# A second PSUM bank for W in a four-layer graph kernel: ScalarE's blocks read a copy of their own

## Chip, core and metric

The kernel runs on one core of a Trainium2 chip. The metric is the device time of one execution in microseconds (us). The engines are TensorE (PE in the rows, PEld for its weight loads), VectorE (DVE), ScalarE (ACT), GpSimd (POOL) and SyncE (SP).

## What is computed

Four pre-normalised graph layers with residuals run on x of 64 batches x 256 nodes x 128 features. Layer 0, the dear one, scores every pair of nodes:

```python
s1 = einsum('bkf,ef->bke', x, W1); s2 = einsum('bkf,ef->bke', x, W2)
pre = s1[:, :, None, :] + s2[:, None, :, :] + b_lin      # 256 x 256 x 256 per batch
e = einsum('bije,e->bij', where(pre >= 0, pre, 0.2 * pre), a) + bias
out = sigmoid(softmax(e, axis=2) @ x)
```

Layer 1 is an edge-gated aggregation with ELU, layer 2 one attention with tanh-bounded logits, layer 3 five steps of a gated recurrent update over the adjacency matrix.

## The kernel before

Batches go in pairs, 32 turns. A turn has two halves of 64 lots, lots 0 to 63 for the first batch of the pair and 64 to 127 for the second. A lot is one row of four groups of nodes and one of two chunks of features: eight blocks of 128 x 256 numbers. A block is max(U[node], W) over all neighbours, where W is the negated projection of the neighbours, so that the leaky ReLU's nonlinear part is a max; its linear part comes as one matmul at the head of a half (line 987). Three engines make the blocks of a lot into a ring of eight places: VectorE the first (lines 596 and 601, one to six blocks an instruction, W read from the PSUM bank W0 or W1), GpSimd the middle ones (line 491, W read from SBUF), ScalarE the last (line 798, Relu of W in SBUF with a bias of U_minus). TensorE then takes the lot with eight matmul records into the score bank S0 or S1 (line 995) and frees the place.

Each engine walks the same 128 lots in program order. Everything else hangs at a lot by tables of numbers: POST (softmax, attention and residual of the half before), PRE (norm, transpose, projection and evacuation for the half to come), LN1, L1, LN2, L2 and L3 for the other layers, which run a turn or two behind. At a lot, an engine first makes its blocks and then does what hangs there; TensorE looks LEAD = 3 lots ahead, so it issues what hangs at lot t behind its lot t - 3. VectorE may hold a few pieces of a lot back and put them between dependent steps (SPARE_BLOCKS, one_piece). Who makes how many blocks in a lot is set by share_blocks: it walks the lots and gives each a triple (VectorE, GpSimd, ScalarE) by a cost for a block on each engine and the costs of the stages of stage_costs, so that the three sums stay level. The half to come is prepared like this: TensorE transposes H0 into the PSUM bank PA, ScalarE copies it (H0T), TensorE projects it into PB (U) and W_bank (W), ScalarE evacuates U with its bias and W into SBUF, VectorE makes U_minus = -U. PA also holds the attention's sums and layer 1's src columns (the last four columns), PB the transposed probabilities.

The names the prediction uses: mT, tr, tz, cand are ScalarE's steps of layer 3; rh, diff, gated, h3T VectorE's; selfT and X2 are VectorE's steps of layer 1.

Of the kernel before, what the change touches and what calls it, by code (L numbers as in the profile page):

```python
# [75 lines left out]

VECTOR_BLOCK, VECTOR_START, SCALAR_BLOCK, POOL_BLOCK = 2.67, 0.69, 3.57, 4.5
LARGEST = 3.4028234e38


def stage_costs():
# [7 lines left out]
    for h in range(2):  # L89
        half = h * LOTS_B  # L90
        put(vector, POST[h], half, score=7, transpose=1.5, residual=3.4)
        put(scalar, POST[h], half, exp=10, copy=4.8, tanh=5)
        put(vector, PRE[h], half, stats=5.5, evacuate=0.6)
        put(scalar, PRE[h], half, norm=5, copy=2.6, evacuate=12)
        put(pool, PRE[h], half, stats=20)
# [15 lines left out]
def share_blocks():  # L111


    vector, scalar, pool = stage_costs()
    shares, v, s, q = [], 0.0, 0.0, 0.0
    for t in range(LOTS):
        def ends(share):
            d, g, a = share
            return sorted((v + VECTOR_START * (1 + d % 2) + d * VECTOR_BLOCK, q + g * POOL_BLOCK, s + a * SCALAR_BLOCK), reverse=True)
# [12 lines left out]
def spare_blocks():  # L132
# [46 lines left out]
def gnn_stack(nc, x, adj, L0_b, L0_a, L1_Wi, L1_bi, L1_We, L1_be, L1_Wn, L1_bn, L1_Wm, L1_bm, L2_q, L2_k, L2_v,  # L179
# [36 lines left out]
    with ExitStack() as ctx:  # L216
# [18 lines left out]
        a_window = sb("a_window", [P, EC, 2 * ROWS - 1])  # L235
        b0_col = sb("b0_col", [P, EC])
        AT_minus = sb("AT_minus", [P, N])
        a_wide = sb("a_wide", [P, EC, P])
# [107 lines left out]
        pre_shift, h0_ready, h0T_psum, h0T_ready = (sem(n) for n in "pre_shift h0_ready h0T_psum h0T_ready".split())  # L346
        uw_psum, u_ready, w_ready, u_minus_ready = (sem(n) for n in "uw_psum u_ready w_ready u_minus_ready".split())

# [178 lines left out]
        def _(dve):  # L527
# [5 lines left out]
            def setup_layer0():  # L533
# [138 lines left out]
            def layer1(t, turn):  # L672
# [6 lines left out]
                if t == L1["edge_copy"]:  # L679
                    dve.wait_ge(edge_psum, pair)  # L680
                    dve.tensor_scalar(src_bias[:], PA[:, SRC_COLS], be[:], 0.5, ALU.add, ALU.mult).then_inc(src_ready, 1)
                if t == L1["mask"]:
# [76 lines left out]
            setup_layer0()  # L759
            pre(PRE[1]["evacuate"], 0, 1)  # L760

# [22 lines left out]
        def _(act):  # L784
            def blocks(turn, t):
# [5 lines left out]
                if p == 0:  # L791

                    act.wait_ge(u_minus_ready, turn.at(2, y + 1))
                    act.wait_ge(w_ready, turn.at(2, y + 1))
                for n in range(BLOCKS - SHARES[t][2], BLOCKS):
                    g, half = group_half(n)
                    i = node(t, n)
                    last = act.activation(ring[:, place, g, half * N:(half + 1) * N], W[:, y, c], ACT.Relu,  # L798
                                          bias=U_minus[:, y, c, i:i + 1])
                last.then_inc(by_act[place], 1)  # L800

            def pre(p, y, value):
# [5 lines left out]
                if p == PRE[1 - y]["copy"]:  # L808
                    act.wait_ge(h0T_psum, value)
                    act.activation(H0T[:, y], PA[:, 0:N], ACT.Copy).then_inc(h0T_ready, 1)  # L810
                if p == PRE[1 - y]["evacuate"]:
                    act.wait_ge(uw_psum, value)
                    for c in range(EC):
                        last = act.activation(U[:, y, c], PB[:, c * N:(c + 1) * N], ACT.Identity, bias=b0_col[:, c:c + 1])  # L814
                    last.then_inc(u_ready, 1)
                    act.activation(W[:, y], W_bank[y][:].rearrange("p (c n) -> p c n", c=EC), ACT.Copy).then_inc(w_ready, 1)

            def post(p, y, value):
# [6 lines left out]
                if p == POST[1 - y]["copy"]:  # L825
                    act.wait_ge(probT_psum, value)
                    act.activation(probT[:], PB[:].rearrange("p (r i) -> p r i", r=NB), ACT.Copy).then_inc(probT_ready, 1)
                if p == POST[1 - y]["tanh"]:
                    act.wait_ge(attn_psum, value)
                    act.wait_ge(half_inv_ready, value)  # L830
                    for r in range(NB):
                        last = act.activation(tanh0[:, r], PA[:, r * P:(r + 1) * P], ACT.Tanh, scale=half_inv[:, r:r + 1])
                    last.then_inc(tanh0_ready, 1)
# [107 lines left out]
        def _(pe):  # L941
# [56 lines left out]

            def pre(p, y, value, bank_read=None):
                if p == PRE[1 - y]["transpose"]:  # L1000
                    pe.wait_ge(h0_ready, value)
                    for r in range(NB):
                        last = pe.transpose(PA[:, r * P:(r + 1) * P], H0[:, y, r], ident[:])
                    last.then_inc(h0T_psum, 1)
                if p == PRE[1 - y]["project"]:
                    pe.wait_ge(h0T_ready, value)
                    if bank_read is not None:

                        pe.wait_ge(*bank_read)
                    for j, bank_ in enumerate((PB, W_bank[y])):  # L1010
                        for c in range(EC):
# [3 lines left out]
            def post(p, y, value):  # L1015
                if p == POST[1 - y]["transpose"]:
                    pe.wait_ge(prob_ready, value)
                    for j in range(NB):
                        for i in range(NB):
                            last = pe.transpose(PB[:, j * N + i * P:j * N + (i + 1) * P], prob[:, i, j * P:(j + 1) * P], ident[:])  # L1020
                    last.then_inc(probT_psum, 1)
                if p == POST[1 - y]["aggregate"]:
                    pe.wait_ge(probT_ready, value)
                    for i in range(NB):
                        for j in range(NB):
                            last = mm(PA[:, i * P:(i + 1) * P], probT[:, j, i * P:(i + 1) * P], H0[:, y, j], j == 0, j == NB - 1)
                    last.then_inc(attn_psum, 1)
# [7 lines left out]
            def layer1(t, turn):  # L1035
# [8 lines left out]
                if t == L1["edge_terms"]:  # L1044
# [3 lines left out]
                    for n in range(4):  # L1048
                        mm(PA[:, SRC_COLS.start + n:SRC_COLS.start + n + 1], xhT[:, n * P:(n + 1) * P], We[:, 0:1])
                    for n in range(4):  # L1050
# [97 lines left out]
            def body(turn):  # L1148
                for t in range(LOTS):
# [12 lines left out]
                    if turn.has_main and (y == 0 or turn.pre_next):  # L1162
                        pre(p, 1 - y, turn.at(2, y + 2), (x3_ready if y else recvT_ready, turn.at(1, 0)) if turn.has_l12 else None)
                    if turn.has_l12:
# [29 lines left out]
```

## Time and profile before

| | |
|---|---|
| median of 3 runs | 5806.69 us (5804.33 to 5818.76) |
| profiled execution, its own time | 5805.18 us |
| its span, first to last instruction | 5803.3 us |
| busy: TensorE / ScalarE / GpSimd / VectorE | 97% / 91% / 86% / 86% |
| TensorE's granted clock, mean | 0.994 |

Busy shares are of the span; a busy TensorE is not TensorE at its peak, as the ends of matmuls are modelled. A granted clock of 1.0 is the 2.4 GHz level. A wait is the idle time of an engine just before an instruction, put down to what ended it. GpSimd's spans are rough.

### The profile page before, as it was taken

The page shows a single profiled execution, that of the slowest core. Times are in us where ns is not written, and L with a number is a line of the kernel's source. Part 1 is how long each engine was busy: PE and PEld are TensorE (multiplying, and loading weights), DVE is VectorE, ACT ScalarE, POOL GpSimd, SP SyncE. Part 2 cuts the span into 40 slices and gives each one's busy share as a digit, 9 for nine tenths or more (in the row PEclk, how much of TensorE's full clock was granted, in tenths as well). Part 3 has the DMA queues.
Part 4 walks back from the last instruction along what each step waited for, and adds up shares of the span by engine and source line. Part 5 has one row for each costly group of instructions (what it writes and reads, how often), then busy time and mean ns, then how long its engine had stood idle before and what let it go on. Part 6 is the DMA issues. An engine that isn't in the chain of part 4 may idle for free.

```text
span 5803.3 us, 127250 instructions
## 1 busy us (share of the span) xinstructions
PE 5645.7 (97%) x40844; PEld 2229.1 (38%) x40844; DVE 4974.7 (86%) x9389; ACT 5268.6 (91%) x12857; POOL 4982.9 (86%) x10246
## 2 busy tenths in 40 slices
PE   8999999999999999999999999999999999999997
PEld 2333333333334333333333333333433333333334
DVE  8888988888888888888898888888888888888883
ACT  8999999999999999999998999999999999999993
POOL 8988988889888888888898888988888888889880
PEclk9999999999999999999999999999999999999999
DMA  0000000000000000000000000000000000000000
GB/s 14 5 3 7 7 8 4 6 7 7 8 6 3 7 7 8 6 3 7 7 7 8 2 7 7 7 8 6 3 7 7 8 6 3 7 7 7 7 5 6
DMA packets 44539, 37.19 MB, mean 6 GB/s; under 512 B 4736, under 2 KB 39552, under 8 KB 43648
## 3 DMA queue, kind: packets, MB, share of 16 engines
q1 hardware_dynamic: 43648, 26.56, 1.5%
q8 instruction: 406, 6.65, 0.5%
q14 instruction: 485, 3.97, 0.2%
HBM read 9.77 MB, written 8.39 MB: 3 GB/s over the span
## 4 chain that ended last, share of the span: by engine, by line
PE 83%; ACT 9%; issue 3%; DVE 3%; POOL 2%; DMA 0%; SPq 0%; POOLq 0%; DVEq 0%; ACTq 0%
PE S L995 52%; PE R L943 13%; ACT ring L798 6%; PE W L943 5%; PE S L943 4%; PE R L1132 2%; PE PA L943 2%; POOL ring L491 1%; PE R L1140 1%; DVE ring L601 1%; PE PB L943 1%; ACT h L840 1%; PE S L987 1%; PE PB L1020 1%; ACT prob L822 0%
## 5 line engine op out<-in xcount | busy, mean ns | idle before, releaser
L491 POOL TENSOR_SCALAR ring<-W,U 128x256 f32<-128x256 f32 x9536 | 4673.8, 509 | 212.8 <-PE S L995 169.3
L798 ACT ACTIVATE ring<-W,U_minus 128x256 f32<-128x256 f32 x10336 | 4239.7, 505 | 0.1
L995 PE MATMUL S<-ring,a_window 128*32 128x512 f32 x32768 | 3732.2, 596 | 52.7 <-DVE ring L601 18.7
L601 DVE TENSOR_TENSOR ring<-U,W 128x512 f32<-128x512 f32 (+1 forms) x3808 | 3187.1, 861 | 3.8 <-PE S L995 3.7
L995 PEld LDWEIGHTS S<-ring,a_window 128*32 128x32 f32 x32768 | 1028.8, 110 | 2464.8 <-issue 2361.9
L596 DVE TENSOR_TENSOR ring<-U,W 128x256 f32<-128x256 f32 x2592 | 1040.4, 407 | 0.0
L462 POOL TENSOR_TENSOR minus_mean<-mv,minus_one 128x4 f32<-128x4 f32 (+1 forms) x160 | 31.5, 197 | 506.8 <-DVE mv L661 469.7
L943 PE MATMUL R<-mT,W 128*128 128x512 f32 (+1 forms) x640 | 332.8, 602 | 2.1 <-ACT mT L902 2.1
L943 PE MATMUL R<-AT,h 128*128 128x256 f32 x1260 | 308.3, 388 | 2.7 <-ACT h L914 2.1
L734 DVE SCALAR_TENSOR_TENSOR rh<-tr,h3T 128x512 f32<-128x512 f32 (+1 forms) x165 | 146.3, 887 | 188.1 <-ACT tr L905 187.8
L738 DVE TENSOR_TENSOR diff<-cand,h3T 128x512 f32<-128x512 f32 (+1 forms) x165 | 192.6, 1167 | 110.3 <-ACT cand L911 110.3
L902 ACT ACTIVATE mT<-R 128x512 f32<-128x512 f32 (+1 forms) x160 | 94.5, 591 | 184.4 <-PE R L943 184.4
L943 PEld LDWEIGHTS R<-AT,h 128*128 128x128 f32 x1260 | 228.9, 192 | 79.0 <-issue 48.6
L943 PEld LDWEIGHTS R<-mT,W 128*128 128x128 f32 x640 | 111.8, 190 | 155.1 <-issue 149.6
L1132 PE MATMUL R<-mT,W 128*128 128x512 f32 (+1 forms) x320 | 165.3, 598 | 0.4 <-ACT tr L905 0.3
L943 PE MATMUL R<-rh,turned 128*128 128x512 f32 (+1 forms) x320 | 161.4, 586 | 0.2 <-DVE rh L734 0.2
L943 PE MATMUL R<-h3T,turned 128*128 128x512 f32 (+1 forms) x320 | 161.3, 586 | 0.0
L465 POOL TENSOR_TENSOR rstd<-var,minus_half 128x4 f32<-128x4 f32 (+1 forms) x160 | 142.8, 892 | 12.5
L908 ACT ACTIVATE tz<-R,bias 128x512 f32<-128x512 f32 (+1 forms) x160 | 108.6, 678 | 44.6 <-PE R L1132 44.5
L690 DVE TENSOR_TENSOR selfT<-xhT,S 128x512 f32<-128x512 f32 x32 | 22.0, 687 | 129.6 <-PE S L943 129.6
L987 PE MATMUL S<-H0T,lin_w 128*128 128x512 f32 x128 | 75.8, 676 | 56.0 <-issue 56.0
L627 DVE TENSOR_SCALAR U_minus<-U 128x512 f32<-128x512 f32 x64 | 33.1, 517 | 107.5 <-ACT U L814 107.5
(173 smaller groups left out, 4070.4 us busy)
## 6 DMA issues: line engine op xcount, KB each, us to landing
X<-in_x SPq DMA_DIRECT2D x64, 128.0 KB, 2.1
X_held<-X SPq DMA_DIRECT2D x32, 256.0 KB, 3.0
out<-OUT SPq DMA_DIRECT2D x64, 128.0 KB, 1.9
raw<-in_L_gnn_w_w SPq DMA_DIRECT2D x3, 128.0 KB, 2.3
A<-in_adj SPq DMA_DIRECT2D x1, 256.0 KB, 2.8
Wn<-in_L_gnn_Wn SPq DMA_DIRECT2D x1, 128.0 KB, 2.5
Wm<-in_L_gnn_Wm SPq DMA_DIRECT2D x1, 128.0 KB, 2.6
rawu<-in_L_gnn_u_w SPq DMA_DIRECT2D x2, 64.0 KB, 2.2
```

The costliest lines, as they stand in the source:

```text
L465: gp.tensor_tensor(rstd_, eps_var, minus_half[:, 0:width], ALU.pow).then_inc(sem_rstd, 1)
L491: last = gp.tensor_scalar(ring[:, place, g, half * N:(half + 1) * N], W[:, y, c], LARGEST, U[:, y, c, i:i + 1], ALU.min, ALU.max)
L596: piece = dve.tensor_tensor(ring[:, place, g, half * N:(half + 1) * N], U[:, y, c, i:i + 1].to_broadcast([P, N]), w, ALU.max)
L601: piece = dve.tensor_tensor(ring[:, place, g:g + groups].rearrange("p g (h j) -> p g h j", h=NB), u.unsqueeze(3).to_broadcast([P, groups, ...
L734: dve.scalar_tensor_tensor(rh[:, cols_], tr[:, cols_], 1.0, h3T[:, cols_], ALU.add, ALU.mult).then_inc(rh_ready, 1)
L738: dve.tensor_tensor(diff[:, cols_], cand[:, cols_], h3T[:, cols_], ALU.subtract).then_inc(diff_ready, 1)
L798: last = act.activation(ring[:, place, g, half * N:(half + 1) * N], W[:, y, c], ACT.Relu, bias=U_minus[:, y, c, i:i + 1])
L908: act.activation(tz[:, cols_], gates[:, cols_], ACT.Tanh, bias=bias3[:, 0:1], scale=0.5).then_inc(tz_ready, 1)
L943: return pe.matmul(dst, lhsT, rhs, start=start, stop=stop)
L987: pe.matmul(S[y][:].rearrange("p (r j) -> p r j", r=NB), lin_w[:], H0T[:, y].unsqueeze(1).to_broadcast([P, NB, N]), start=True, stop=False ...
L995: last = pe.matmul(S[y][g * ROWS:(g + 1) * ROWS, :], a_window[:, c, ROWS - 1 - row:2 * ROWS - 1 - row], ring[:, place, g], start=False, st ...
L1132: pe.matmul(gates[:, cols_], W345[:, 0], mT[:, cols_], start=False, stop=True, skip_group_check=True).then_inc(z_psum, 1)
```

## The change

Banks PA and PB become V0 and V1 (V by the half's number). V of a half holds, one after the other, the transposed H0, the projection U, then a copy of W that ScalarE makes PSUM to PSUM and from which its blocks read, and after the half the transposed probabilities and the attention's sums. U_minus moves from VectorE to ScalarE, which makes it from the bank with a negated bias. VectorE's blocks keep W0 and W1, GpSimd's the SBUF copy. A half's blocks now wait for w_ready, which comes with the copy into V. TensorE gets one wait more, for src_ready, ahead of the transposes at lot 46 (behind its lot 43). The planner gets other numbers: a start cost of 2.2 for each lot of GpSimd, dearer norm, copy and evacuation on ScalarE, no evacuation on VectorE. By these numbers the 1024 blocks of a turn go (VectorE, GpSimd, ScalarE) 435, 253, 336 in place of 403, 298, 323. VectorE's spare place at the score step goes.

```diff
-VECTOR_BLOCK, VECTOR_START, SCALAR_BLOCK, POOL_BLOCK = 2.67, 0.69, 3.57, 4.5
+VECTOR_BLOCK, VECTOR_START, SCALAR_BLOCK, POOL_BLOCK, POOL_START = 2.67, 0.69, 3.57, 4.5, 2.2
...
-        put(scalar, PRE[h], half, norm=5, copy=2.6, evacuate=12)
+        put(scalar, PRE[h], half, norm=7.7, copy=3.6, evacuate=24)
...
-        q += g * POOL_BLOCK + pool[t]
+        q += POOL_START + g * POOL_BLOCK + pool[t]
...
-        for at in (POST[h]["score"], POST[h]["transpose"], PRE[h]["stats"]):
+        for at in (POST[h]["transpose"], PRE[h]["stats"]):
...
-        PA, PB = bank("PA"), bank("PB")
+        W_scalar = side = [bank("V0"), bank("V1")]
...
-                if p == PRE[1 - y]["evacuate"]:
-                    dve.wait_ge(u_ready, value)
-                    dve.tensor_scalar(U_minus[:, y], U[:, y], -1.0, None, ALU.mult).then_inc(u_minus_ready, 1)
...
-                    act.wait_ge(u_minus_ready, turn.at(2, y + 1))
                     act.wait_ge(w_ready, turn.at(2, y + 1))
...
-                    last = act.activation(ring[:, place, g, half * N:(half + 1) * N], W[:, y, c], ACT.Relu,
+                    last = act.activation(ring[:, place, g, half * N:(half + 1) * N], W_scalar[y][:, c * N:(c + 1) * N], ACT.Relu,
...
                     for c in range(EC):
-                        last = act.activation(U[:, y, c], PB[:, c * N:(c + 1) * N], ACT.Identity, bias=b0_col[:, c:c + 1])
+                        last = act.activation(U[:, y, c], side[y][:, c * N:(c + 1) * N], ACT.Identity, bias=b0_col[:, c:c + 1])
                     last.then_inc(u_ready, 1)
-                    act.activation(W[:, y], W_bank[y][:].rearrange("p (c n) -> p c n", c=EC), ACT.Copy).then_inc(w_ready, 1)
+                    for c in range(EC):
+                        act.activation(U_minus[:, y, c], side[y][:, c * N:(c + 1) * N], ACT.Identity, bias=minus_b0[:, c:c + 1], scale=-1.0)
+                    act.activation(W[:, y], W_bank[y][:].rearrange("p (c n) -> p c n", c=EC), ACT.Copy).then_inc(u_evacuated, 1)
+                    act.wait_ge(u_evacuated, value)
+                    act.activation(W_scalar[y][:], W_bank[y][:], ACT.Copy).then_inc(w_ready, 1)
...
                 if p == PRE[1 - y]["transpose"]:
+                    if src_read is not None:
+                        pe.wait_ge(*src_read)
                     pe.wait_ge(h0_ready, value)
```

On ScalarE, at the end of a turn's first half (lots 60 to 65), before:

```order
L902 ACTIVATE mT<-R0 128x512
L798 ACTIVATE ring<-W,U_minus 128x256 x3
L814 ACTIVATE U<-PB,b0_col 128x256 x2
L816 ACTIVATE W<-W1 128x512
L798 ACTIVATE ring<-W,U_minus 128x256 x5
L206 REGISTER_ALU
L798 ACTIVATE ring<-W,U_minus 128x256 x6
L840 ACTIVATE h2<-X2,shift,rstd 128x128 x4
L905 ACTIVATE tr<-R1,bias3 128x512
```

and after:

```order
L902 ACTIVATE mT<-R0 128x512
L794 ACTIVATE ring<-V0,U_minus 128x256 x2
L810 ACTIVATE U<-V1,b0_col 128x256 x2
L813 ACTIVATE U_minus<-V1,minus_b0 128x256 x2
L814 ACTIVATE W<-W1 128x512
L816 ACTIVATE V1<-W1 128x512
L794 ACTIVATE ring<-V0,U_minus 128x256 x4
L206 REGISTER_ALU
L794 ACTIVATE ring<-V1,U_minus 128x256 x6
L840 ACTIVATE h2<-X2,shift,rstd 128x128 x4
L905 ACTIVATE tr<-R1,bias3 128x512
```

Three instructions came in behind U, and two blocks fewer stand between mT and tr.

On VectorE at the same place (lots 60 to 64), before:

```order
L696 TENSOR_TENSOR X2<-S1,X1_shifted 128x512
L601 TENSOR_TENSOR ring<-U,W0 128x512
L627 TENSOR_SCALAR U_minus<-U 128x512
L601 TENSOR_TENSOR ring<-U,W0 128x512
L654 BN_STATS st<-X2 128x6 x4
L601 TENSOR_TENSOR ring<-U,W0 128x512
L659 MEMSET wait_carrier 128x1
L661 BN_AGGR mv<-st 128x2 x4
L601 TENSOR_TENSOR ring<-U,W0 128x512
L596 TENSOR_TENSOR ring<-U,W0 128x256
L206 REGISTER_ALU
L601 TENSOR_TENSOR ring<-U,W1 128x1024
```

and after:

```order
L694 TENSOR_TENSOR X2<-S1,X1_shifted 128x512
L603 TENSOR_TENSOR ring<-U,W0 128x512
L598 TENSOR_TENSOR ring<-U,W0 128x256
L603 TENSOR_TENSOR ring<-U,W0 128x512
L652 BN_STATS st<-X2 128x6 x4
L603 TENSOR_TENSOR ring<-U,W0 128x512
L657 MEMSET wait_carrier 128x1
L659 BN_AGGR mv<-st 128x2 x4
L603 TENSOR_TENSOR ring<-U,W0 128x1024
L206 REGISTER_ALU
L603 TENSOR_TENSOR ring<-U,W1 128x1024 x4
```

U_minus is gone, and the lots around it have larger pieces.

On VectorE at lot 51 (selfT, diff and the held pieces), before:

```order
L596 TENSOR_TENSOR ring<-U,W0 128x256 x2
L690 TENSOR_TENSOR selfT<-xhT,S1 128x512
L738 TENSOR_TENSOR diff<-cand,h3T 128x512
L596 TENSOR_TENSOR ring<-U,W0 128x256
L742 SCALAR_TENSOR_TENSOR gated<-tz,diff 128x512
L596 TENSOR_TENSOR ring<-U,W0 128x256
L746 SCALAR_TENSOR_TENSOR h3T<-gated,h3T 128x512
```

and after:

```order
L598 TENSOR_TENSOR ring<-U,W0 128x256
L688 TENSOR_TENSOR selfT<-xhT,S1 128x512
L736 TENSOR_TENSOR diff<-cand,h3T 128x512
L598 TENSOR_TENSOR ring<-U,W0 128x256
L740 SCALAR_TENSOR_TENSOR gated<-tz,diff 128x512
L603 TENSOR_TENSOR ring<-U,W0 128x512
L744 SCALAR_TENSOR_TENSOR h3T<-gated,h3T 128x512
```

The last piece of the lot, behind gated, has two blocks in place of one.

## Rows read from the trace of the kernel before

**Rows 1.** The page, part 1: busy us, share of the span, instructions.

```profile
PE 5645.7 (97%) x40844; PEld 2229.1 (38%) x40844; DVE 4974.7 (86%) x9389; ACT 5268.6 (91%) x12857; POOL 4982.9 (86%) x10246
```

**Rows 2.** Windows: PE, PEld, DVE, ACT, POOL busy, granted clock; first and fifth turn.

```profile
14.00:157.00 143.00, 130.67 (x1077) 34.75 (x1078) 130.57 (x236) 137.08 (x346) 139.05 (x309) 1.00 0.01 4
833.50:1011.90 178.40, 175.18 (x1279) 69.52 (x1282) 155.21 (x292) 164.36 (x402) 156.29 (x321) 1.00 0.02 6
```

**Rows 3.** Timeline of TensorE: start, length, instruction, [idle before and its end].

```profile
113.15 1.97 PE L995 MATMUL S<-ring,a_window 128*32 128x512 f32 x16 [0.29 <-POOL ring L491]
115.41 1.06 PE L995 MATMUL S<-ring,a_window 128*32 128x512 f32 x8 [0.29 <-POOL ring L491]
...
1904.30 8.79 PE L995 MATMUL S<-ring,a_window 128*32 128x512 f32 x80
...
2019.83 1.06 PE L995 MATMUL S<-ring,a_window 128*32 128x512 f32 x8 [0.78 <-DVE ring L601]
```

**Rows 4.** Groups by line: count | busy us, mean ns | idle before.

```profile
L491 POOL TENSOR_SCALAR ring<-W,U 128x256 f32<-128x256 f32 x9536 | 4673.8, 509 | 212.8 <-PE S L995 169.3 <-issue 35.9 <-ACT W L816 7.6
L798 ACT ACTIVATE ring<-W,U_minus 128x256 f32<-128x256 f32 x10336 | 4239.7, 505 | 0.1
L995 PE MATMUL S<-ring,a_window 128*32 128x512 f32 x32768 | 3732.2, 596 | 52.7 <-DVE ring L601 18.7 <-POOL ring L491 15.8 <-issue 14.9
...
L814 ACT ACTIVATE U<-PB,b_col 128x256 f32<-128x256 f32 x128 | 52.5, 462 | 3.9 <-PE W L943 3.9
...
L816 ACT ACTIVATE W<-W 128x512 f32<-128x512 f32 x64 | 37.9, 593 | 0.0
...
L627 DVE TENSOR_SCALAR U_minus<-U 128x512 f32<-128x512 f32 x64 | 33.1, 517 | 107.5 <-ACT U L814 107.5
```

**Rows 5.** TensorE's waits from 300 to 5655 us: total, times, longest.

```profile
PE S L987 <- issue: 56.0, 28, 2.3
PE S L995 <- DVE ring L601: 15.9, 24, 0.8
...
PE S L995 <- POOL ring L491: 3.5, 6, 1.6
```

**Rows 6.** TensorE's waits in the first 300 us.

```profile
PE S L995 <- POOL ring L491: 12.3, 29, 1.6
...
PE S L995 <- DVE ring L601: 2.8, 3, 1.6
```

**Rows 7.** Timeline of ScalarE at the end of a first half.

```profile
1997.82 0.60 ACT L902 ACTIVATE mT<-R 128x512 f32<-128x512 f32 x1 [3.49 <-PE R L943]
...
1999.51 0.82 ACT L814 ACTIVATE U<-PB,b_col 128x256 f32<-128x256 f32 x2
...
2000.70 4.50 ACT L798 ACTIVATE ring<-W,U_minus 128x256 f32<-128x256 f32 x11
```

**Rows 8.** VectorE's block pieces by size, whole kernel.

```profile
L601 DVE TENSOR_TENSOR ring<-U,W 128x512 f32<-128x512 f32 x2464 | 1643.5, 672 | 3.7 <-PE S L995 3.7
L601 DVE TENSOR_TENSOR ring<-U,W 128x1024 f32<-128x1024 f32 x1344 | 1585.2, 1207 | 0.0
L596 DVE TENSOR_TENSOR ring<-U,W 128x256 f32<-128x256 f32 x2592 | 1040.4, 407 | 0.0
```

**Rows 9.** Timeline of VectorE around lots 51 and 60 to 73 of a turn.

```profile
1982.63 1.02 DVE L738 TENSOR_TENSOR diff<-cand,h3T 128x512 f32<-128x512 f32 x1
...
1984.51 0.41 DVE L596 TENSOR_TENSOR ring<-U,W 128x256 f32<-128x256 f32 x1
...
2000.36 0.43 DVE L627 TENSOR_SCALAR U_minus<-U 128x512 f32<-128x512 f32 x1 [2.99 <-ACT U L814]
...
2008.95 1.27 DVE L601 TENSOR_TENSOR ring<-U,W 128x512 f32<-128x512 f32 x2
...
2015.13 3.09 DVE L738 TENSOR_TENSOR diff<-cand,h3T 128x512 f32<-128x512 f32 x1 [0.36 <-ACT cand L911]
```

**Rows 10.** The chain that ended last, in order of time: lots 47 to 51.

```profile
1981.99 4.43 PE S L995 x40
```

More of the change, by code:

```diff
@@ L346, in gnn_stack @@
         pre_shift, h0_ready, h0T_psum, h0T_ready = (sem(n) for n in "pre_shift h0_ready h0T_psum h0T_ready".split())
-        uw_psum, u_ready, w_ready, u_minus_ready = (sem(n) for n in "uw_psum u_ready w_ready u_minus_ready".split())
+        uw_psum, u_ready, w_ready, u_evacuated = (sem(n) for n in "uw_psum u_ready w_ready u_evacuated".split())
         max_ready, prob_ready = sem("max_ready"), sem("prob_ready")
@@ L538, in setup_layer0 @@
                 dve.wait_ge(pe_const, 1)
+                dve.tensor_scalar(minus_b0[:], b0_col[:], -1.0, None, ALU.mult)
                 dve.tensor_scalar(AT_minus[:], R0[:, N:2 * N], -1.0, None, ALU.mult)
@@ L680, in layer1 @@
                     dve.wait_ge(edge_psum, pair)
-                    dve.tensor_scalar(src_bias[:], PA[:, SRC_COLS], be[:], 0.5, ALU.add, ALU.mult).then_inc(src_ready, 1)
+                    dve.tensor_scalar(src_bias[:], side[1][:, SRC_COLS], be[:], 0.5, ALU.add, ALU.mult).then_inc(src_ready, 1)
                 if t == L1["mask"]:
@@ L831, in post @@
                     for r in range(NB):
-                        last = act.activation(tanh0[:, r], PA[:, r * P:(r + 1) * P], ACT.Tanh, scale=half_inv[:, r:r + 1])
+                        last = act.activation(tanh0[:, r], side[y][:, r * P:(r + 1) * P], ACT.Tanh, scale=half_inv[:, r:r + 1])
                     last.then_inc(tanh0_ready, 1)
@@ L997, in lot, with pre @@
                 last.then_inc(freed[place], 1)
-            def pre(p, y, value, bank_read=None):
+            def pre(p, y, value, bank_read=None, src_read=None):
                 if p == PRE[1 - y]["transpose"]:
+                    if src_read is not None:
+                        pe.wait_ge(*src_read)
                     pe.wait_ge(h0_ready, value)
                     for r in range(NB):
-                        last = pe.transpose(PA[:, r * P:(r + 1) * P], H0[:, y, r], ident[:])
+                        last = pe.transpose(side[y][:, r * P:(r + 1) * P], H0[:, y, r], ident[:])
                     last.then_inc(h0T_psum, 1)
@@ L1009, in pre @@
                         pe.wait_ge(*bank_read)
-                    for j, bank_ in enumerate((PB, W_bank[y])):
+                    for j, bank_ in enumerate((side[y], W_bank[y])):
                         for c in range(EC):
@@ L1048, in layer1 @@
                     for n in range(4):
-                        mm(PA[:, SRC_COLS.start + n:SRC_COLS.start + n + 1], xhT[:, n * P:(n + 1) * P], We[:, 0:1])
+                        mm(side[1][:, SRC_COLS.start + n:SRC_COLS.start + n + 1], xhT[:, n * P:(n + 1) * P], We[:, 0:1])
                     for n in range(4):
@@ L1162, in body @@
                     if turn.has_main and (y == 0 or turn.pre_next):
-                        pre(p, 1 - y, turn.at(2, y + 2), (x3_ready if y else recvT_ready, turn.at(1, 0)) if turn.has_l12 else None)
+                        pre(p, 1 - y, turn.at(2, y + 2), (x3_ready if y else recvT_ready, turn.at(1, 0)) if turn.has_l12 else None,
+                            (src_ready, turn.at(1, 0)) if turn.has_l12 and y == 0 else None)
                     if turn.has_l12:
```

14 lines of the change are left out of this document (7 added, 7 removed).

## The prediction

> **What bounds the kernel now.** I read the busy shares first: TensorE 97%, ScalarE 91%, VectorE and GpSimd 86% [rows 1]. A share is an average, so next come the windows: in a steady turn of 178.4 us TensorE is busy for 175.18 at a granted clock of 1.00, the 2.4 GHz level, ScalarE for 164.36, GpSimd for 156.29, VectorE for 155.21 [rows 2]. TensorE busy could still be TensorE slowed by late blocks, so I look at its rate: 80 block matmuls stand back to back in 8.79 us, 0.109 us each [rows 3], and the 32,768 of the kernel cover 3732.2 us, 0.114 each [rows 4]. It runs at its own rate nearly always. What TensorE then waits for, by the waits of the stretch from 300 to 5655 us: 56.0 us at the loop's jump, put down to issue and not to data; 15.9 us for VectorE's blocks; 3.5 us for GpSimd's; for ScalarE's nothing [rows 5]. In the first 300 us (one turn without layers 1 to 3, one without layer 3) it waits 12.3 us for GpSimd's blocks and 2.8 us for VectorE's [rows 6]. So producers have 19.4 + 15.1 = 34.5 us to give back, about 0.6%, whatever they save themselves. A wait costs somewhat more than its entry: from one GpSimd wait to the next two lots take 2.26 us (113.15 to 115.41), where 16 matmuls at 0.109 take 1.74, so the 0.29 listed costs 0.52 [rows 3].
>
> **ScalarE.** A block from the SBUF copy has a step of (4.50 - 0.505) / 10 = 0.3995 us, mean and run of 11 blocks in [rows 4, 7]. No row shows a Relu block read from PSUM. The nearest is U, which has the same shape, a bias per partition and a PSUM source: two take 0.82 us and one 0.462, a step of 0.36 [rows 4, 7]. The bounds are 0.36 and 0.40 (no gain); I take 0.36, the same engine form. The planner's new numbers give ScalarE 336 blocks a turn for 323: 336 x 0.36 = 121.0 us against 323 x 0.3995 = 129.0, so -8.0. Added at each of two preparations: two U_minus (0.72) and the copy into V (0.59), and the wait for its own W copy, which no row prices: between 0 and 0.3 us, I take 0.1. That is 1.4 us each, 2.8 a turn. Net -5 us a turn. None of it shows in the time by itself, as no TensorE wait is for ScalarE.
>
> **VectorE.** It takes 435 blocks for 403. By size the pieces go from 81, 77 and 42 (of one, two, four blocks) to 69, 66, 57 and one of six. Pieces in a row overlap by 2 x 0.672 - 1.27 = 0.074 us [rows 8, 9], so they step 0.333, 0.598 and 1.133 us, a six some 1.67: 120.6 us before, 128.7 after, +8.1. U_minus goes, -2 x 0.52 [rows 4]. +7 us a turn on 155.2 stays under 175. The question is where it lands. VectorE stops for TensorE or ScalarE at a dozen places in a turn, and such a stop swallows lateness from before it; the one at U_minus is 2.99 us long [rows 9]. What counts is extra work between a stop and a lot that TensorE reaches at once. I see two such lots.
>
> Lot 51: selfT, diff, then two held pieces with gated between. The last ends at 1984.51 + 0.41 = 1984.92; TensorE's fifth lot of a run of 40 matmuls from 1981.99 starts near 1985.4 [rows 9, 10]. That is 0.46 us of room, and the new share makes a held piece two blocks: +0.27. The room is enough by 0.1 to 0.2 us; I count nothing.
>
> Lot 73: TensorE waits 0.78 us here [rows 3], and this place makes most of the 24 waits and 15.9 us. VectorE has waited 0.36 us for cand, and its diff then takes 3.09 us [rows 9]. cand ends a ScalarE stretch that begins when TensorE releases mT [rows 7]. There 27 blocks become 25 (3 + 11 + 12 + 1 against 2 + 4 + 6 + 12 + 1): 10.8 us to 9.0, and the preparation adds 1.4. cand comes 0.4 us earlier. VectorE comes in time: it loses the 2.99 stop and the 0.43 of U_minus [rows 9], and gets four more blocks, 1.2 us, between X2 and the end of lot 73. The new stop for w_ready before lot 64 replaces the old one: behind it stand lots 64 on, and TensorE is the only one who waits for those. With U at 1999.51 now [rows 7] and one block fewer ahead of it (3 x 0.3995 against 2 x 0.36), w_ready comes at 1999.0 + 0.72 + 0.72 + 0.6 + 0.6 + 0.1 = 2001.7, 1.4 us behind the start of U_minus at 2000.36, and VectorE has by then done most of lots 62 and 63, which it used to do after it. So the wait gets shorter by some 0.35 us in each turn that has one: -0.35 x 24 = **-8 us**, with bounds of 0 and -15.9.
>
> What diff's 3.09 us becomes no row can tell: at lot 51 the same instruction takes 1.02 [rows 9], so most of it is a hold and not work. By the Trainium skill (SBUF — State Buffer, section "Who interferes with whom") a VectorE instruction with two SBUF inputs contends with GpSimd reading SBUF on one shared port pair, and issue order decides who blocks. By that rule GpSimd's lighter share could shorten the hold, and the sum here would be -15.9 where the row as it stands gives -8.
>
> **GpSimd.** 298 blocks become 253, at 4673.8 / 9536 = 0.49 us each [rows 4]: -22 us a turn. Its waits in TensorE's list (12.3 and 3.5 us, 35 of them) should go; as listed they are worth 15.8 us, and at 0.22 more for each, 23; I take the middle, 19. In the first turn VectorE takes over part: it is busy for 130.57 of 143 us there [rows 2], +7 makes 137.6, just under GpSimd's 139.05, and TensorE already waits for it in the first 60 us. I take +7 back. The first preparation lies on the path, +1.4. Together **-11 us**, with bounds of +8 (all waits change owner) and -23.
>
> **TensorE.** The same matmuls into other banks. The wait for src_ready before lot 43's transposes costs nothing: VectorE writes src_bias in its lot 42, and TensorE cannot start lot 43 before VectorE has finished it; behind it on the queue stand only the transposes and lot 44.
>
> **Sum.** Against the profiled execution, 5805.2 us: -8 - 11 = **5786**; the median of the runs, 5806.7, lies 1.5 us above the profiled one.
>
> **Rivals.** (1) The hold at lot 73 shrinks: all 15.9 us at lot 73 go and the first turns give their 15.8 as listed and 23 with refill, less 8: 5805 - 15.9 - 15 = 5774. For it: GpSimd has a seventh fewer blocks. Against: the hold is nearly the same in every turn. (2) A PSUM source is no faster for a Relu block. Then 25 x 0.3995 + 1.4 puts cand 0.6 us later, x 30 turns = +18, less 11: 5812. Against: U's step. (3) Slower: the hold of lot 73 also falls on lot 51, where the room is now some 0.15 us. A hold of 3.09 for 1.02 makes TensorE wait 1.9 us a turn: +57 over 30 turns, less 19: 5843. It decides the sign from 0.8 us of extra hold in that lot (0.15 of room and 19 / 30), and reaches +0.3% from 1.4. For it: where the hold falls depends on how far GpSimd has come, and that moves in every lot. Against: VectorE needs the port no more often there than now. (4) The change moves load but waits only change owner: 5800 to 5810. For it: VectorE gains what GpSimd loses, and TensorE's 175 us remain. (5) TensorE is not the bound. Then the time follows ScalarE, the next busiest: -5.2 x 32 = -166, 5639. TensorE's list, which has no wait for ScalarE, speaks against it [rows 3, 5]. The Trainium skill (Perfetto Trace Analysis, section "Identifying the Most-Contended Engine") holds that matmul busy share is no good measure, as matmuls are pipelined; by that rule this rival would weigh more. The trace, with its step of 0.109 us against a mean of 0.114, doesn't bear that out here.
>
> **Numbers.** Forecast 0.50, rival 1 0.12, 2 0.10, 3 0.10, 4 0.15, 5 0.03. A measurement of this kernel can tell about 0.3% (17 us) from no change, so faster means under 5789. The forecast's own spread (5772 to 5800) lies 0.30 below that line and 0.20 above. Faster: 0.30 + 0.12 + 0.03 = 0.45. Within: 0.20 + 0.07 of rival 2 + 0.15 = 0.42. Slower: 0.10 + 0.03 = 0.13. The range runs from 5764, where 34.5 us of waits and part of their refill are gone, to 5824, rival 2 with lot 51 late by 0.4 us a turn as well; rivals 3 and 5 are left out.
>
> **What would show it.** A ring step of 0.36 us on ScalarE; VectorE busy near 162 us in a steady turn, ScalarE 159, GpSimd 134; no U_minus row on VectorE; TensorE's waits for GpSimd gone from the first 320 us; waits for VectorE at lot 73 fewer or shorter than 0.4 us, none at lot 51. Wrong if waits for VectorE exceed 16 us in the steady turns, if the ring step stays at 0.40, or if TensorE's busy time in a turn leaves 175 us.

## The result and the profile after

The changed kernel takes 5784.64 us (median of 7 executions, 5782.73 to 5788.03), the kernel before 5806.69 beside it: 0.9961 of it, 95% interval 0.9950 to 0.9972, 22 us less. The profiled execution took 5785.0 us, its span is 5783.2; before, 5805.2 and 5803.3. One thing must be known to read any later number here: the kernel before has executions of two lengths, near 5803 and near 5783 us, and all seven beside this result were of the longer kind (section on b0 below).

Part 1 of the page, with the columns of [rows 1]:

```profile
PE 5636.8 (97%) x40844; PEld 2225.0 (38%) x40844; DVE 5093.1 (88%) x9102; ACT 5163.4 (89%) x13465; POOL 4269.7 (74%) x8806
```

The load has moved as planned: GpSimd from 4982.9 to 4269.7, ScalarE down a little, VectorE up by 118. TensorE is at 97% still. The windows of [rows 2], first and fifth turn:

```profile
14.00:157.00 143.00, 131.03 (x1094) 36.19 (x1098) 142.24 (x233) 137.43 (x376) 124.39 (x275) 1.00 0.01 3
833.50:1011.90 178.40, 176.47 (x1286) 68.05 (x1278) 159.21 (x285) 160.87 (x421) 133.97 (x275) 0.99 0.02 6
```

The third number after the span is VectorE: in the first turn it is now busy 142.24 of 143 us. It has become the busiest there. TensorE's waits from 300 to 5640 us (compare [rows 5]):

```profile
PE S L987 <- issue: 60.6, 28, 2.4
PE S L995 <- issue: 17.3, 23, 1.1
PE S L995 <- POOL ring L492: 1.7, 2, 0.9
PE S L995 <- DVE ring L598: 0.3, 1, 0.3
PE S L995 <- ACT ring L794: 0.3, 1, 0.3
```

The 24 waits for VectorE, 15.9 us, are gone. The gap at the loop's jump (line 987, where each pass of the hardware loop starts its first matmuls) is 60.6 for 56.0. In the first 300 us (compare [rows 6]) the waits for GpSimd are fewer, and those for VectorE more:

```profile
PE S L995 <- POOL ring L492: 4.4, 5, 1.6
PE S L995 <- DVE ring L598: 4.2, 7, 1.8
PE S L995 <- DVE ring L603: 4.0, 5, 1.4
```

VectorE at lot 73, where [rows 9] have a diff of 3.09 us:

```profile
2004.21 0.41 DVE L598 TENSOR_TENSOR ring<-U,W 128x256 f32<-128x256 f32 x1
2005.51 0.77 DVE L736 TENSOR_TENSOR diff<-cand,h3T 128x512 f32<-128x512 f32 x1 [0.90 <-ACT cand L911]
2006.21 0.41 DVE L598 TENSOR_TENSOR ring<-U,W 128x256 f32<-128x256 f32 x1
```

It waits longer for cand (0.90 for 0.36), and diff is not held. ScalarE's preparation:

```profile
1989.69 0.85 ACT L810 ACTIVATE U<-V,b_col 128x256 f32<-128x256 f32 x2
1990.40 0.87 ACT L813 ACTIVATE U_minus<-V,minus_b 128x256 f32<-128x256 f32 x2
1991.12 0.64 ACT L814 ACTIVATE W<-W 128x512 f32<-128x512 f32 x1
1991.79 0.58 ACT L816 ACTIVATE V<-W 128x512 f32<-128x512 f32 x1
1992.28 3.75 ACT L794 ACTIVATE ring<-V,U_minus 128x256 f32<-128x256 f32 x10
```

Ten blocks from PSUM take 3.75 us with one of some 0.5 at the end: a step of 0.36 us. Over the whole trace the starts of neighbouring blocks lie 0.356 us apart in the median, and 0.399 in the trace before.

**Where the 20.1 us of the two spans went**, by the start of each turn's first block matmul and the end of the last lot: start 14.4 to 15.7, +1.3. First two turns 143.47 to 139.71 and 151.06 to 147.95, -6.9. From the third turn to the end of the last lot 5353.2 to 5334.3, -18.9; of this, lots 72 to 80 give -20.9 over the 30 turns, and the jump and what is near it cost 2. From there to the end of the span 141.2 to 145.5, +4.3. The windows of that last stretch, before and after:

```profile
5662.10:5803.30 141.20, 97.72 (x378) 65.77 (x378) 44.50 (x114) 53.55 (x112) 7.74 (x15) 0.90 0.02 6
5637.70:5783.20 145.50, 101.64 (x379) 68.22 (x378) 44.50 (x114) 53.55 (x112) 8.26 (x16) 0.87 0.02 6
```

VectorE and ScalarE work as long in both; TensorE is busy 3.9 us longer, at a granted clock of 0.87 in place of 0.90.

### The profile page after: what moved, and what is told of

The parts are those of the page before. It is cut to its first block, busy times and chain, and to the rows that moved or that the text cites. A ratio compares the mean times of both kernels' runs of the same rounds, so it can differ in the third digit from the quotient of the medians.

```text
span 5783.2 us, 126103 instructions
## 1 busy us (share of the span) xinstructions
PE 5636.8 (97%) x40844; PEld 2225.0 (38%) x40844; DVE 5093.1 (88%) x9102; ACT 5163.4 (89%) x13465; POOL 4269.7 (74%) x8806
## 4 chain that ended last, share of the span: by engine, by line
PE 92%; DVE 4%; ACT 2%; issue 2%; POOL 0%; DMA 0%; SPq 0%; POOLq 0%; DVEq 0%; ACTq 0%
PE S L995 59%; PE R L943 15%; PE W L943 5%; PE S L943 4%; PE V L943 3%; DVE ring L603 3%; PE R L1134 2%; PE R L1142 1%; PE S L987 1%; ACT ring L794 1%; PE V L1022 1%; DVE ring L598 1%; PE V L1005 0%; PE W L1034 0%; PE S L1034 0%
## 5 line engine op out<-in xcount | busy, mean ns | idle before, releaser
L492 POOL TENSOR_SCALAR ring<-W,U 128x256 f32<-128x256 f32 x8096 | 3944.6, 506 | 705.5 <-PE S L995 622.0
L794 ACT ACTIVATE ring<-V,U_minus 128x256 f32<-128x256 f32 x10752 | 4101.1, 598 | 33.3 <-issue 32.1
L603 DVE TENSOR_TENSOR ring<-U,W 128x512 f32<-128x512 f32 (+1 forms) x3968 | 3556.2, 928 | 35.8 <-ACT V L816 28.8
L598 DVE TENSOR_TENSOR ring<-U,W 128x256 f32<-128x256 f32 x2208 | 894.3, 408 | 0.0
L732 DVE SCALAR_TENSOR_TENSOR rh<-tr,h3T 128x512 f32<-128x512 f32 (+1 forms) x165 | 131.9, 800 | 174.5 <-ACT tr L905 172.1
L736 DVE TENSOR_TENSOR diff<-cand,h3T 128x512 f32<-128x512 f32 (+1 forms) x165 | 116.6, 707 | 123.2 <-ACT cand L911 123.1
L987 PE MATMUL S<-H0T,lin_w 128*128 128x512 f32 x128 | 74.3, 663 | 60.6 <-issue 60.6
L911 ACT ACTIVATE cand<-R,bias 128x512 f32<-128x512 f32 (+1 forms) x160 | 121.5, 759 | 1.3 <-PE R L943 1.3
```

The costliest lines, as they stand in the source:

```text
L492: last = gp.tensor_scalar(ring[:, place, g, half * N:(half + 1) * N], W[:, y, c], LARGEST, U[:, y, c, i:i + 1], ALU.min, ALU.max)
L598: piece = dve.tensor_tensor(ring[:, place, g, half * N:(half + 1) * N], U[:, y, c, i:i + 1].to_broadcast([P, N]), w, ALU.max)
L603: piece = dve.tensor_tensor(ring[:, place, g:g + groups].rearrange("p g (h j) -> p g h j", h=NB), u.unsqueeze(3).to_broadcast([P, groups, ...
L732: dve.scalar_tensor_tensor(rh[:, cols_], tr[:, cols_], 1.0, h3T[:, cols_], ALU.add, ALU.mult).then_inc(rh_ready, 1)
L911: act.activation(cand[:, cols_], messages[:, cols_], ACT.Tanh, bias=bias3[:, 2:3]).then_inc(cand_ready, 1)
L987: pe.matmul(S[y][:].rearrange("p (r j) -> p r j", r=NB), lin_w[:], H0T[:, y].unsqueeze(1).to_broadcast([P, NB, N]), start=True, stop=False ...
```

## Experiments

Times of one group were taken beside the same runs of the kernel before: e1 to e4 beside 5785.68 us (10 executions, 5780 to 5790), b0, a0, e5 and e6 beside 5803.45 (15, of which 14 lie between 5798 and 5807), e7 to e10 beside 5784.38 (24, 22 of them between 5779 and 5787). The theories changed on the way: A and B are about the hold of diff, C and D about the loop's jump, H about the port. A steady turn was cut into pieces of eight lots, from one block matmul's start to the next, and averaged over 26 turns. All pieces but these are equal within 0.05 us in all kernels (e3 has another, lots 24 to 40). The last column is the time from the third turn to the end of the last lot in which TensorE's granted clock was 0.50, its 1.2 GHz level:

```
             lots    lots 120   lead of the slowest   gap at L987   first two   profiled    1.2 GHz
             72-80   to 8       at lot 127 (us)       28 turns      turns       run (us)      (us)
before       13.40   20.14      1.10 VectorE          56.0          294.5       5805.2           34.1
b0           12.73   19.99      1.05 VectorE          56.8          295.4       5782.0           20.5
changed      12.73   20.31      1.07 VectorE          60.6          287.7       5785.0           23.9
a0           12.74   20.00      1.07 VectorE          56.2          286.8       5777.5           13.7
e1           12.73   19.33      1.60 VectorE          41.4          293.0       5760.7            0.0
e2           12.74   20.60      0.53 VectorE          69.2          300.2       5806.0           47.8
e3           12.73   20.19      1.07 VectorE          61.2          301.6       5834.7           51.2
e4           12.76   19.23      1.60 VectorE          39.5          295.3       5759.6            0.0
e5           12.73   19.18      2.33 ScalarE          35.9          295.0       5756.5            0.0
e6           12.74   19.33      2.36 ScalarE          39.9          287.3       5753.3            3.4
e7           12.77   19.90      1.27 VectorE          51.8          295.6       5780.4           13.7
e8           12.73   19.51      2.33 ScalarE          42.8          286.9       5759.0            0.0
e9           12.75   19.56      1.60 VectorE          44.6          295.3       5771.6            0.0
e10          12.74   19.43      1.80 VectorE          41.7          296.9       5765.4            0.0
```

A lead is the time from the end of an engine's last block of a lot to TensorE's first matmul of that lot, the median over the turns.

Of the 61 stretches at that level, 57 stand right behind the jump, where TensorE has just been idle. One such stretch of the kernel before, and the one after it:

```profile
488.04:491.45 3.41, 3.41 (x11) 0.66 (x14) 3.41 (x11) 3.41 (x10) 3.31 (x7) 0.50 0.00 0
491.45:494.80 3.35, 3.35 (x36) 1.92 (x32) 3.35 (x8) 3.35 (x12) 3.35 (x9) 1.00 0.02 5
```

TensorE has 11 matmuls in the first and 36 in the second. Over all fourteen profiles, lots 120 to 8 without the gap itself take 18.53 us in the mean at the 57 jumps with such a stretch and 17.90 at the 335 without: 0.6 us each, 10 of them in the kernel before. The seven traces with the shortest gaps (35.9 to 44.6 us) have one stretch between them. So a shorter gap is worth more than its entry in TensorE's list; that the shorter gap is what keeps the clock up was not tried by itself.

### e1: the banks without the shares

```diff
-        put(scalar, PRE[h], half, norm=7.7, copy=3.6, evacuate=24)
+        put(scalar, PRE[h], half, norm=5, copy=2.6, evacuate=12)
...
-        q += POOL_START + g * POOL_BLOCK + pool[t]
+        q += g * POOL_BLOCK + pool[t]
...
-        for at in (POST[h]["transpose"], PRE[h]["stats"]):
+        for at in (POST[h]["score"], POST[h]["transpose"], PRE[h]["stats"]):
```

> The changed kernel with the planner's numbers and the spare lots of the kernel before: 403/298/323 blocks a turn for VectorE, GpSimd and ScalarE, banks, copy V and U_minus on ScalarE as changed. Theory A (the hold of diff at lot 73 comes from GpSimd's unbroken run of blocks, so it needs the new shares to go): diff stays at 2.6 to 3.1 us there, only cand comes earlier, the 15.9 us of waits for VectorE become about 8, GpSimd's 12.3 and 3.5 us stay: 5795 to 5800. Theory B (what counted is that VectorE lost its U_minus stop and that cand comes earlier): diff near 0.8 us, no wait for VectorE after 300 us, GpSimd's waits stay: 5787 to 5791.

Measured 5760.73 us, ratio 0.9958 (0.9944 to 0.9972). Faster than both theories said, and neither explains it: the kernel before beside it was, by its length, not held at lot 73 either. The gain lies at the loop's jump, 41.4 us for b0's 56.8, and in the clock behind it.

### e2: the shares without the banks

```diff
-        put(scalar, PRE[h], half, norm=5, copy=2.6, evacuate=12)
+        put(scalar, PRE[h], half, norm=7.7, copy=3.6, evacuate=24)
...
-        q += g * POOL_BLOCK + pool[t]
+        q += POOL_START + g * POOL_BLOCK + pool[t]
```

> The kernel before with nothing but the changed kernel's planner numbers and spare lots: 435/253/336 blocks, ScalarE reads W in SBUF, VectorE still makes U_minus. Theory A: GpSimd idles ahead of lot 74, diff falls to 0.7 to 0.8 us, most of the 15.9 us at lot 73 and of the GpSimd waits go, less some us where ScalarE's 13 more blocks at 0.40 us make cand later: 5783 to 5792. Theory B: the stop at U_minus stays and cand is later, so lot 73 waits 16 us or more, and only the first turns gain: 5797 to 5812.

The spare place at the score step goes too, as in the changed kernel. Measured 5806.27, ratio 1.0039 (1.0025 to 1.0052): 21 us longer. No hold at lot 73, yet the jump's gap is 69.2 us, and the first two turns take 4.8 us more than b0's. The shares by themselves cost time.

### e3: ScalarE's blocks from SBUF

```diff
-last = act.activation(ring[:, place, g, half * N:(half + 1) * N], W_scalar[y][:, c * N:(c + 1) * N], ACT.Relu,
+last = act.activation(ring[:, place, g, half * N:(half + 1) * N], W[:, y, c], ACT.Relu,
```

> The changed kernel, but ScalarE's Relu blocks read the SBUF copy W again; the copy into V is still made. ScalarE's step is then 0.40 us for 0.36, 336 x 0.04 = 13.4 us more a turn on 160.9, so 174.3, just under TensorE's 175.4. If TensorE stays the bound and ScalarE has slack nearly everywhere: within 5 us of the changed kernel, 5783 to 5790. If cand at lot 73 is what sets the end there (the prediction's step): cand 1 us later, inside VectorE's lead of 1.7 us, so still no wait: same range. If the faster source is what the change lives from: ScalarE paces whole stretches, waits for it appear in TensorE's list, 5800 to 5840.

Measured 5834.22, ratio 1.0081 (1.0068 to 1.0095). Against a0, the same kernel otherwise, the span is 57.4 us longer: 14.8 in the first two turns, some 35 in lots 24 to 40 (9.47 for 8.50 and 14.10 for 13.98 in the mean, over 30 turns), 9 at the jump and behind it (5 of them its gap). TensorE's list:

```profile
PE S L987 <- issue: 61.2, 28, 2.7
PE S L995 <- DVE ring L598: 24.6, 16, 2.1
```

The waits are not for ScalarE but for VectorE, in the 16 turns in which diff was held at lot 29 for 2.2 to 2.7 us. So the hold can sit in another lot, as rival 3 feared, here with ScalarE's step at 0.399 us.

### e4 and e9: U_minus alone

```diff
-dve.tensor_scalar(U_minus[:, y], U[:, y], -1.0, None, ALU.mult).then_inc(u_minus_ready, 1)
...
+for c in range(EC):
+    last = act.activation(U_minus[:, y, c], PB[:, c * N:(c + 1) * N], ACT.Identity, bias=minus_b0[:, c:c + 1], scale=-1.0)
+last.then_inc(u_minus_ready, 1)
```

> The kernel before with one thing changed: ScalarE makes U_minus from the bank (two activations, 0.72 us) and VectorE's stop for it is gone; shares, banks and the source of ScalarE's blocks as before. By the prediction's step (cand sets when diff can start): cand 0.7 us later at lot 73, the wait there grows from 0.5 to about 1 us, in 30 turns: 5815 to 5825. Theory B (the stop was the cause): VectorE reaches lot 73 early, the wait goes: 5788 to 5795. Theory A (the hold is GpSimd's): diff is still held 2.6 to 3.1 us, 5805 to 5825.

Measured 5764.99, ratio 0.9966 (0.9953 to 0.9978): nearly all of e1's gain, and from the jump again (39.5 us).

> The kernel of the run e4_u_minus_on_scalar again, beside the kernel before where that is held at lot 73. If U_minus alone moves diff away from the hold: no execution near 5780 to 5790, all near 5762, ratio 0.993. If the hold is a matter of the execution and not of this edit: some executions near 5780, 19 us above the others. In both, VectorE's lead at lot 127 is 1.6 us for 1.1 and the gap at the loop's jump near 40 us for 56.

Measured 5771.66, ratio 0.9980 (0.9970 to 0.9989), ten executions between 5768 and 5774. No held one among them, but the kernel before had next to none beside it either, so whether U_minus alone avoids the hold stays open. The lead of 1.60 us at lot 127 came again; the gap is 44.6 us where near 40 was expected, with a loop branch of 3.67 us in the mean for e4's 3.49, and the time is 10 us above the 5762 expected.

### b0 and a0: both kernels again

> The kernel before, profiled beside the experiments. If the wait at lot 73 belongs to the kernel: TensorE's list again has near 24 waits for VectorE of 0.6 to 0.8 us, lots 72 to 80 take 13.40 us in a turn, and the span from lot 120 to the next lot 0 plus lots 0 to 8 is 20.1 us. If the hold of diff comes and goes from run to run: lots 72 to 80 take 12.73 us here, and 0.67 x 28 = 19 us of the time go with it.

The profiled execution took 5782.0 us, nine others 5797 to 5808. Its list has no wait for VectorE, and diff at lot 73 is short:

```profile
2011.76 0.70 DVE L738 TENSOR_TENSOR diff<-cand,h3T 128x512 f32<-128x512 f32 x1 [0.34 <-ACT cand L911]
```

So the hold belongs to an execution, not to the kernel: in one trace of it 24 turns of 30 are held at lot 73, in the other none, and lots 72 to 80 differ by 20.9 us in all, which is the distance between the two lengths.

> The changed kernel, profiled beside the experiments. Theory C (TensorE's loop jump is a branch of 3.6 us that starts when the last block of lot 127 is there, and VectorE's lead at lot 127 says how much of it is hidden): VectorE's lead there is again 1.07 us and the gap before the first matmuls of a turn near 2.2 us, 60 us in all. Theory D (the gap is a matter of the chip on the day): the gap differs from 60.6 us by more than 10 while the lead is the same.

Measured 5776.83 us (4 executions, 5773 to 5778), ratio 0.9953 (0.9937 to 0.9968). The lead is 1.07 us again and the gap 56.2 for 60.6; theory C stands, within 10 us. None of the changed kernel's eleven executions lies 19 us above the others.

### e5, e6 and e10: a longer lead at the last lot

What the jump waits for is seen in the records of TensorE's own sequencer (min/median/max of one, in ns), before and after:

```profile
L211 PEldq COMPARE_BRANCH  x29: 83/3530/3885, 483.7 to 5485.3; - x29
```

```profile
L211 PEldq COMPARE_BRANCH  x29: 83/3768/3925, 476.1 to 5462.1; - x29
```

The loop's branch takes 3.3 to 3.9 us (29 of them, the last is not taken: 83 ns). It starts 0.17 us after VectorE's last block of lot 127 in the ten traces with a lead of 0.53 to 1.60 us, although TensorE still has matmuls to run for 1.4 to 2.5 us. The first block matmul of the next turn follows 5.2 to 5.4 us behind that block (5.30 before, 5.39 changed, 5.17 in e1, 5.32 in e2). The gap is thus what is left of the branch when TensorE runs dry, and VectorE's lead hides the rest. The Trainium skill (Runtime: NRT & Kernel Launch, section "Instruction fetch mechanics") says that a taken branch whose target is not in the small window of loaded instructions has to fetch it first, and the engine stalls. The trace agrees: in each of the 392 taken branches of the fourteen profiles one packet of 16,384 bytes starts on the instruction queue (q8) 0.94 to 1.62 us after the branch does and takes 0.88 to 1.89 us, and the branch ends 1.23 to 1.91 us after it has landed. The fourteen branches not taken have none.

```diff
+SHARES[124], SHARES[127] = (2, 4, 2), (2, 3, 3)
```

This line behind SHARES is added to e1 (e5) and to the kernel before (e10), and this one to the changed kernel (e6):

```diff
+SHARES[123], SHARES[126], SHARES[127] = (2, 3, 3), (4, 3, 1), (2, 4, 2)
```

> The banks with the old shares (the run e1_banks_old_shares) and three blocks of VectorE's moved to GpSimd close ahead of the loop's end: lot 124 as 2, 4, 2 and lot 127 as 2, 3, 3. Theory C: VectorE's lead at lot 127 grows from 1.60 to about 2.4 us, GpSimd's falls from 3.82 to about 2.3, so the branch starts 0.7 us earlier and the gap falls from 41 to about 21 us: 20 us faster than e1_banks_old_shares, ratio to before near 0.992. Theory D, or a branch that waits for TensorE's own end: no change from e1_banks_old_shares, 0.9958.

Measured 5756.13, ratio 0.9919 (0.9906 to 0.9933). VectorE's lead is as expected, but the gap fell from 41.4 to 35.9 only, not to 21: theory C has no limit, and there is one.

> The changed kernel with five blocks of VectorE's moved to GpSimd in the last lots: 123 as 2, 3, 3, lot 126 as 4, 3, 1 and lot 127 as 2, 4, 2. Theory C: VectorE's lead at lot 127 goes from 1.07 to about 2.4 us, GpSimd's from 4.62 to about 2.2, ScalarE's stays 2.36; the branch starts 1.1 us earlier, the gap falls from 60 to about 30 us: 30 us faster than the changed kernel, ratio to before near 0.991. Theory D: no change from the changed kernel.

Measured 5751.51, ratio 0.9911 (0.9896 to 0.9926), 25 us below a0 beside it: 16 by the list at the jump, where the gap is 39.9 us and not the 30 expected, 4 in the last stretch, the rest mostly in the clock behind the jump and in one held diff of a0. It beats both kernels. One jump of it, and one of the changed kernel:

```profile
1896.34 1.12 PE L988 MATMUL S<-H0T,lin_w 128*128 128x512 f32 x2 [1.12 <-issue]
```

```profile
1905.94 1.12 PE L987 MATMUL S<-H0T,lin_w 128*128 128x512 f32 x2 [2.13 <-issue]
```

In e5 and e6 the branch no longer starts 0.17 us behind the last block but 0.7 us, in both some 2.64 us ahead of TensorE's end of lot 127 (also in e8, and in e10, which has just this lead). That is how far ahead its sequencer gets here, so beyond a lead of some 1.8 us (2.64 + 0.17 less the 1.04 from the lot's first matmul to its end) nothing more is hidden.

> The kernel before with three blocks of VectorE's moved to GpSimd close ahead of the loop's end (lot 124 as 2, 4, 2, lot 127 as 2, 3, 3), nothing else. Theory C (the jump's branch starts when the last block of lot 127 is there, though not earlier than 2.6 us ahead of TensorE's own end of that lot): VectorE's lead at lot 127 goes from 1.1 to 1.9 us, the gap from 56 to about 38 us, some 18 to 22 us faster than the kernel before in the same state of its hold at lot 73, ratio 0.9965. Rival: the shorter gaps seen so far came with U_minus and the banks: no change, 56 us.

Measured 5765.42, ratio 0.9970 (0.9959 to 0.9981), 19 us below the kernel before, with the gap at 41.7 (38 expected): two shares changed, no bank touched. Theory C holds on the unchanged kernel.

### e7 and e8: cand in PSUM

```diff
-act.activation(cand[:, cols_], messages[:, cols_], ACT.Tanh, bias=bias3[:, 2:3]).then_inc(cand_ready, 1)
+act.activation(messages[:, cols_], messages[:, cols_], ACT.Tanh, bias=bias3[:, 2:3]).then_inc(cand_ready, 1)
...
-dve.tensor_tensor(diff[:, cols_], cand[:, cols_], h3T[:, cols_], ALU.subtract)
+dve.tensor_tensor(diff[:, cols_], messages[:, cols_], h3T[:, cols_], ALU.subtract)
```

> The kernel before with one thing changed: ScalarE writes cand back into the bank of messages, so that VectorE's diff reads one operand from PSUM and one from SBUF. Theory H (what holds diff is VectorE and GpSimd sharing their way to SBUF, and only an instruction with both operands in SBUF is held): no diff over 1.1 us in any lot and any execution, no waits for VectorE at lot 73; 19 us faster than the kernel before where that is held (ratio 0.9967), equal where it is not. Rival: the hold has another cause, in diff's write or its wait for cand: diff still takes 2.6 to 3.1 us at lot 73 in most turns, ratio near 1.000.

Measured 5781.33, ratio 0.9995 (0.9986 to 1.0004); the kernel before was hardly ever held beside it, so the time tells nothing. The trace does:

```profile
L742 DVE SCALAR_TENSOR_TENSOR gated<-tz,diff x165: 424/1036/3495, 344.6 to 5773.8; 128x512 f32<-128x512 f32 x155, 128x256 f32<-128x256 f32 x10
L738 DVE TENSOR_TENSOR diff<-R,h3T x160: 424/692/694, 343.7 to 5772.1; 128x512 f32<-128x512 f32 x155, 128x256 f32<-128x256 f32 x5
```

With one operand in PSUM diff is never held (692 in the median, 694 at most). The next instruction with two operands in SBUF, gated, is held in its place, 80 times over 1.3 us, where in both traces of the kernel before it never was.

> The changed kernel with the last lots of the run e6_new_shares_tail and cand in PSUM. Theory H: nothing is held at lot 73 in that kernel already, so the same time as it, 5745 to 5757, ratio near 0.991; diff shorter than 0.8 us everywhere. Rival (diff's length still costs TensorE something somewhere): faster than 5745.

Measured 5759.01, ratio 0.9959 (0.9945 to 0.9972): no gain over e6, and 2 us outside the range expected. The branch takes 3.81 us in the mean here, 3.66 in e6.

## Why the prediction was right and wrong

The time came out 1.4 us below the forecast, and that is luck: lot 73 gave 20.9 us for the 8 forecast and the first turns 5.6 for 11, while the loop's jump, with the clock behind it, cost 2 and the last stretch 4.3, and neither of these two is in the sum.

**The bound.** TensorE is the bound, and its 175 us a turn did not change (175.4 and 176.5 in two windows): right. **"Producers have 34.5 us to give back" was wrong**: I put the 56 us at the jump down to issue and the clock at nothing. Some 14 to 20 of them depend on how early VectorE finishes lot 127, as e4 (39.5), e5 (35.9) and e10 (41.7) show, and the low clock behind the jump goes with them. The change touches that lead twice: U_minus leaves VectorE at lot 125, +0.5 us, and lots 123 to 127 get 20 VectorE blocks for 18, which takes it back (1.10 before, 1.07 after). So nothing was seen of it in the time. e1, with the first alone, has 1.60, and is 16.5 us shorter by span than a0.

**ScalarE, VectorE, GpSimd.** Step 0.36; busy in a steady turn 159.2, 160.9 and 134.0 us where 162, 159 and 134 were forecast: right within 3. That a PSUM source is really faster, e3 shows (0.399 us from SBUF, the kernel otherwise the same). Without it the cost is dearer than rival 2 priced it, 57 us over the same kernel where rival 2 lies 26 over the forecast, and for the most part by another way: a hold at lot 29, not a later cand at lot 73.

**Lot 51.** No wait there: right, with a lead of 0.53 us for the 0.15 to 0.2 feared.

**Lot 73, -8 us, was missized.** All went: -20.9 in lots 72 to 80. The step that failed is that the hold stays and an earlier cand only shifts it. cand did come earlier, 0.30 us for the 0.4 forecast (16.99 us behind mT's start for 17.29), but b0, with its cand at 17.29, has no wait at lot 73 either. The hold is not a constant 3.09 us. Rival 1 has what the profile shows (the hold shrinks), but its reason, GpSimd's lighter share, is not shown either, since the kernel before loses the hold as well, without any edit.

What the hold goes with can be told in part. Over twelve traces, 45 of 1201 diffs that were issued while a GpSimd block ran took more than 1.3 us, none of 779 issued with GpSimd idle; 39 of the 45 were issued 0.33 to 0.38 us into the last block of a GpSimd lot, where some 160 were issued between 0.32 and 0.40 (in the held trace 0.37 to 0.38 at lot 73, in b0 mostly 0.31 to 0.33, in the changed kernel 0.24, in the middle one of three blocks). The moment goes with the hold but doesn't decide it alone: in the held trace six diffs at that same moment took 1.09 us.

The Trainium skill (SBUF — State Buffer, section "Who interferes with whom") holds that a VectorE instruction with two SBUF inputs contends with GpSimd reading SBUF on one shared port pair, and that issue order decides who blocks. The trace agrees in part: diff was never held with one operand in PSUM (e7), nor with GpSimd idle. But two SBUF operands are not what every held instruction has. half_inv, a tensor_scalar of 128x2, has one:

```profile
L644 DVE TENSOR_SCALAR half_inv<-inv_sum x64: 168/329/2172, 96.2 to 5665.2; 128x2 f32<-128x2 f32 x64
```

In the kernel before 23 of these 64 take over 1.3 us, all beside GpSimd; over the fourteen profiles it takes 0.17 us at most the 15 times that GpSimd is idle. And a GpSimd block is over in 0.47 us, while the hold spans five or six of them. What lets VectorE in at last was not tried.

**First turns, -11, was missized.** -5.6 with the start. GpSimd's waits went from 12.3 to 4.4 us and not to nothing, and those for VectorE, busy for 142.24 of 143 us in the first turn where 137.6 was forecast, rose from 3.3 to 8.2. Neither half of the change does it alone (e1 293.0, e2 300.2, e4 295.3 us for the two turns, the changed kernel 287.7), and e3, which has both but not the PSUM source, takes 301.6: the shares need ScalarE's faster step.

**src_ready**: no wait, right. **The last stretch**, +4.3 us, was not foreseen. It goes with TensorE's clock: over the fourteen profiles it takes 141.1 to 145.5 us, with 28 to 38 us of it at the 1.2 GHz level, and the two rise together (correlation 0.95). Both profiles of the changed kernel have 145.5 and 38 us, e6, which differs in three lots, 141.5 and 28. What lowers the clock more often there was not tried.

**Taken together**: against executions of the kernel before that are not held, the change is worth some 5 us (b0 5780.1, a0 5775.4 by span, one profile each): 8.6 from the first two turns, less what the last stretch takes back. Nearly all of the 22 us measured is the hold. The changed kernel was held at lot 73 in none of its eleven executions, two by profile and the others by their times; that it never can be is not shown.

## What to carry to other kernels

In this kernel's hardware loop the last producer of the last piece of work decides when the bound engine's sequencer can take its branch; leave the slowest producer a lead there, by giving it less just ahead of the loop's end (three blocks of 1024 were worth 19 us here). When the same instruction takes 0.7 us in one place and 3.1 in another, look at it in a second execution of the same kernel before pricing an edit by it. A balance of shares by sums over a turn says nothing on the two or three lots where a lead is short.

## What the runs showed of the hardware that was not expected

TensorE's loop branch: 3.3 to 4.3 us over all profiles, 83 ns when not taken; the same branch takes VectorE 60 to 68 ns in its records and opens no gap on it. The mean of a kernel's branches varies between executions (3.49 to 3.81 us), worth some 9 us of time in 28 turns. It follows the instruction packet that each taken branch has: 1.04 us long in the mean in e4, where the branch takes 3.49, and 1.41 in e8, where it takes 3.81.

ScalarE's blocks step faster from PSUM (0.36 for 0.40 us), yet each is recorded as longer:

```profile
L794 ACT ACTIVATE ring<-V,U_minus 128x256 f32<-128x256 f32 x10752 | 4101.1, 598 | 33.3 <-issue 32.1 <-PE S L995 1.2
```

598 ns for 505 in [rows 4]. Pipelined instructions overlap, so the recorded length of one says little of what the next one waits; the difference of starts does.
